# Moving the last batch's norm, router and choice from the end of attention into the first shared steps of the expert part

## The diff under test

The last batch's x update, norm, router, sigmoid and keeping of rows leave attention's end and go between the pieces of the first shared steps; its choice goes into the second, the tile list into the third. The first shared weights are loaded into a buffer that outlives the attention part (attention's qk, turned and rotated lie in it until then). The product waits for one third of the split weights at a time.

```diff
@@ Core
+        self.early_loaded = [self.sem(f"early_loaded_{q}") for q in range(3)]
@@ attention_part, memory
-        qk, turned, rotated = sb("qk", [P, 2, 2 * D]), sb("turned", [P, 2, 2 * D]), sb("rotated", [P, 2, 2 * D])
+        qk, turned, rotated = (c.early[:, n].rearrange("p (u n) -> p u n", u=2) for n in range(3))
@@ attention_part, sync
+                sp.wait_ge(rot_done, NT * B)
+                for q in range(3):
+                    sp.dma_start(c.early[:, q], a["experts"][0][:, q]).then_inc(c.early_loaded[q], 16)
@@ attention_part, gpsimd
-                norm.invert(pool, B - 1)
@@ attention_part, tensor
-                ds.rank(pe, B - 2, sc_ps[:, 3, 0:NT * E])
-                next_by_feature(B - 1, False)
-                route(B - 1)
@@ attention_part, scalar
-                modulate(B - 1)
-                act.wait_ge(logits_kept, B)
-                ds.probabilities(act, B - 1)
@@ attention_part, vector
                 gate_rows(B - 1)
-                update_x(B - 1)
-                moments(B - 1)
-                normalise(B - 1)
-                ds.place_tokens(dve, B - 2, sc_ps[:, 3, 0:NT * E])
-                keep_logits(B - 1)
@@ silu_experts_part, sync
-                for q in range(PARTS):
-                    load_weights(0, q, a["experts"][0])
+                sp.dma_start(router_w[:], a["router_w"].rearrange("(k p) e -> p k e", p=P)).then_inc(router_loaded, 16)
+                sp.dma_start(router_bias[:], a["L1_ffn_routing_bias"].unsqueeze(0).broadcast_to([P, E])
+                             ).then_inc(router_loaded, 16)
@@ silu_experts_part, gpsimd
+                norm.invert(pool, 0)
                 LATE = 3
@@ silu_experts_part, tensor
+                def last_by_feature():
+                    pe.wait_ge(ds.placed, B - 1)
+                    pe.wait_ge(xn_done, 1)
+                    transposes(nc.tensor, c, tp_ps, last_rows).then_inc(xT_done, 1)
+
+                def route_last():
+                    pe.wait_ge(router_loaded, 32)
+                    pe.wait_ge(next_done, 1)
+                    for t in range(NT):
+                        for k in range(KC):
+                            last = nc.tensor.matmul(route_ps[:, t * E:(t + 1) * E], c.hT[:, k, B - 1, t * P:(t + 1) * P],
+                                                    router_w[:, k, :], start=k == 0, stop=k == KC - 1)
+                    last.then_inc(logits_done, 1)
+
+                def beside_first(i):
+                    if i == 1:
+                        ds.rank(pe, B - 2, rank_ps)
+
+                def beside_second(i):
+                    if i == 1:
+                        route_last()
+                        ds.make_rows(pe, B - 1, 0, tp_ps[:, 1, :])
+                    elif i == 3:
+                        pe.wait_ge(ds.rows_kept, 2 * B - 1)
+                        ds.make_rows(pe, B - 1, 1, tp_ps[:, 1, :])
+
                 def count_tokens():
 
+                    pe.wait_ge(ds.rows_kept, 2 * B)
...
-                def step(n, base, sets):
-
-                    pe.wait_ge(w_split, PARTS * sets)
+                def step(n, base, sets, beside=None):
+
+                    pe.wait_ge(w_split, PARTS * (sets - 1) + 1)
                     pe.wait_ge(h_split, n + 1)
                     for i in range(IC):
                         if i >= 2:
 
                             pe.wait_ge(gu_done, base + i - 1)
+                            pe.wait_ge(w_split, PARTS * (sets - 1) + 2)
...
+                        if beside is not None:
+                            beside(i)
+                    pe.wait_ge(w_split, PARTS * sets)
                     pe.wait_ge(down_read, n + 1)
...
+                step(0, 0, 1, beside_first)
+                last_by_feature()
+                step(1, IC, 1, beside_second)
                 count_tokens()
-                step(0, 0, 1)
+                with pe.Fori(2, BEFORE) as n:
+                    step(n, n * IC, 1)
                 pe.wait_ge(ds.placed, B)
                 pe.wait_ge(listed, 1)
-                for half in range(2):
-                    ds.make_rows(pe, B - 1, half, tp_ps[:, half, :])
-                with pe.Fori(1, BEFORE) as n:
-                    step(n, n * IC, 1)
-                pe.wait_ge(ds.rows_kept, 2 * B)
@@ silu_experts_part, scalar
+                def modulate_last():
+                    act.wait_ge(xT_done, 1)
+                    for k in range(KC):
+                        last = nc.scalar.activation(c.hT[:, k, B - 1, :], tp_ps[:, k, :], ACT.Identity,
+                                                    bias=c.mod[:, 1, SB, k, B - 1:B], scale=c.mod[:, 1, CB, k, B - 1:B])
+                    last.then_inc(next_done, 1)
+
+                def beside_second(i):
+                    if i == 1:
+                        ds.keep_rows(act, B - 1, 0, tp_ps[:, 1, :])
+                        act.wait_ge(logits_kept, 1)
+                        ds.probabilities(act, B - 1)
+                    elif i == 3:
+                        ds.keep_rows(act, B - 1, 1, tp_ps[:, 1, :])
...
                 step(0, 0, 1)
-                for half in range(2):
-                    ds.keep_rows(act, B - 1, half, tp_ps[:, half, :])
-                with act.Fori(1, BEFORE - 1) as n:
+                modulate_last()
+                step(1, IC, 2, beside=beside_second)
+                with act.Fori(2, BEFORE - 1) as n:
                     step(n, n * IC, n + 1)
@@ silu_experts_part, vector
+                def update_last():
+                    nc.vector.tensor_tensor(c.x[:, B - 1], c.x[:, B - 1], last_rows, ALU.add).then_inc(last_added, 1)
+
+                def beside_step_0(i):
+                    if i == 0:
+                        dve.wait_ge(last_added, 1)
+                        norm.gather(lambda t: c.x[:, B - 1, t, :])
+                        norm.aggregate(dve, 0)
+                    elif i == 1:
+                        ds.place_tokens(dve, B - 2, rank_ps)
+                    elif i == 2:
+                        norm.apply(dve, 0, last_rows, lambda t: c.x[:, B - 1, t, :], xn_done)
+
+                def beside_step_1(i):
+                    if i == 1:
+                        dve.wait_ge(logits_done, 1)
+                        nc.vector.tensor_tensor(c.logits[:, B - 1], route_ps.rearrange("p (t e) -> p t e", t=NT),
+                                                router_bias[:].unsqueeze(1).broadcast_to([P, NT, E]),
+                                                ALU.add).then_inc(logits_kept, 1)
+                    elif i == 2:
+                        ds.choose(dve, B - 1)
+
+                def beside_step_2(i):
+                    if i == 0:
+                        list_tiles()
...
-                ds.choose(dve, B - 1)
                 rest_of_h(0, 0)
                 for q in range(PARTS):
                     split_weight_rests(0, q, 0)
+                update_last()
+                products(0, 0, 1, beside=beside_step_0)
+                dve.wait_ge(c.constants, 64)
+                add_shared(0, 0)
+                products(1, IC, 2, beside=beside_step_1)
+                add_shared(1, 1)
                 ds.place_tokens(dve, B - 1, rank_ps)
-                list_tiles()
-                dve.wait_ge(c.constants, 64)
-                with dve.Fori(0, BEFORE - 1) as b:
-                    products(b, b * IC, b + 1)
-                    add_shared(b, b)
+                products(2, 2 * IC, 3, beside=beside_step_2)
+                add_shared(2, 2)
+                products(3, 3 * IC, 4)
+                add_shared(3, 3)
                 products(BEFORE - 1, (BEFORE - 1) * IC, None, 1)
@@ program
             c.end_part()
+            c.early = ctx.enter_context(nc.sbuf_tensor("early", [P, 3, 4 * D], F32, side="right"))
```

More of the change, by code:

```diff
@@ L1387, in load, with attention_part @@
         sp.dma_start(self.router_w[:], a["router_w"].rearrange("(k p) e -> p k e", p=P)).then_inc(self.loaded, 16)
-def attention_part(c, tables, ds, w_qk, w_v, w_o):
+def attention_part(c, a, tables, ds, w_qk, w_v, w_o):
     nc = c.nc
@@ L2119, in sb @@
             return c.sb("e1_" + name, shape, dt, ctx)
-        raw, w = sb("raw", [P, PARTS, CHUNK]), sb("w", [P, 2, 2, PARTS, CHUNK], F32R)
+        raw = c.early
+        w = sb("w", [P, 2, 2, PARTS, CHUNK], F32R)
         h_parts, hidden = sb("h_parts", [P, 2, KC, S], F32R), sb("hidden", [P, 2, IC, S], F32R)
@@ L2132, in silu_experts_part @@
         pads = sb("pads", [P, E], I32)
+        eps, router_w, router_bias = sb("eps", [P, NT]), sb("router_w", [P, KC, E]), sb("router_bias", [P, E])
+        norm = Norm(c, ctx, "e1_norm", eps[:])
+        last_rows = c.hT_store[:, B - 1].rearrange("p k s -> p (k s)").rearrange("p (t d) -> p t d", d=D)
         of_tile = sb("of_tile", [P, TILES, E])
@@ L2139, in silu_experts_part @@
         tile_e, tile_shift = sb("tile_e", [P, TILES]), sb("tile_shift", [P, TILES])
-        over = gu_silu[:, 2 * S:2 * S + E * RUNGS].rearrange("p (e k) -> p e k", e=E)
```

(44 more changed lines are left out.)

## The computation

```python
x = x + ga * _L1_attn_ref(h, ...)                 # attention
h = _layernorm(x, axis=-1) * (1 + cb) + sb        # norm and modulation
x = x + gb * _L1_ffn_ref(h, ...)                  # experts

def _L1_ffn_ref(x, ...):
    shared = jax.nn.silu(xt @ sg_w.T) * (xt @ su_w.T) @ sd_w.T
    logits = xt @ router_w.T + routing_bias
    probs = jax.nn.sigmoid(logits)
    topk_p, topk_idx = jax.lax.top_k(probs, TOP_K)          # 2 of 8 experts
    topk_p = topk_p / jnp.sum(topk_p, axis=-1, keepdims=True)
    ...
    h = jax.nn.silu(g) * u                                  # each chosen expert
    ...
    return (shared + routed).reshape(orig_shape)
```

## The kernel as it stood

| | before |
|---|---|
| time, median of 3 runs (lowest to highest) | 1639.29 us (1638.04 to 1639.85) |
| profiled execution: its time, its span | 1638.98 us, 1637.2 us |
| TensorE busy, whole span | 1479.5 us, 90% |
| VectorE busy / ScalarE busy, whole span | 1139.5 us, 70% / 930.2 us, 57% |
| TensorE busy, granted clock from 1110 to 1115 us | 1.09 of 5 us, 0.50 |
| from 1115 to 1120 us | 3.40 of 5 us, 0.50 |
| from 1120 to 1125 us | 1.05 of 5 us, 0.50 |
| from 1125 to 1130 us | 1.45 of 5 us, 0.50 |
| from 1130 to 1136 us | 3.52 of 6 us, 0.51 |
| from 1144 to 1160 us | 16.00 of 16 us, 1.00 |

### Profiler output for the unedited kernel

One profiled execution on the slowest core, in us unless ns is written; L12 is line 12 of the kernel. 1 busy time (PEld: TensorE's weight loads), 2 busy tenths in 40 slices (PEclk: granted clock), 3 DMA queues, 4 the chain that ended last, 5 costly groups with the idle time before them and its releaser, 6 DMA issues. The chain is left out here.

```text
span 1637.2 us, 29233 instructions
## 1 busy us (share of the span) xinstructions
PE 1479.5 (90%) x10406; PEld 1182.1 (72%) x10406; DVE 1139.5 (70%) x2334; ACT 930.2 (57%) x1172; POOL 416.1 (25%) x413
## 2 busy tenths in 40 slices
PE   6899999869999977889989989875999999999998
PEld 4788888757788764445445545444889999999987
DVE  4577777568788785575685675545557878787868
ACT  2566665435555534775575575652337777777752
POOL 1122322330010021222143233222213333333330
PEclk9899999979999997999999899896999999999999
DMA  7000000210000000400000000003227888888864
GB/s 271 1 1 0 0 0 0 78 41 1 0 0 0 0 26 1 157 2 1 4 25 18 15 25 18 18 21 137 82 85 210 235 233 234 232 235 230 236 161 154
DMA packets 65455, 130.51 MB, mean 80 GB/s; under 512 B 8249, under 2 KB 38754, under 8 KB 64866
## 3 DMA queue, kind: packets, MB, share of 16 engines
q1 hardware_dynamic: 51074, 110.37, 21.4%
q0 software_dynamic: 14304, 19.15, 5.7%
HBM read 97.50 MB, written 32.00 MB: 79 GB/s over the span
## 5 line engine op out<-in xcount | busy, mean ns | idle before, releaser
L1821 ACT ACTIVATE at_wide<-at_sc_ps 128x2048 f32<-128x2048 f32 x128 | 240.5, 1879 | 121.8 <-PE at_sc_ps L1657 120.2
L2270 POOL DMA_INDIRECT sums<-e_y,e_row_ids x78 | 121.6, 1559 | 249.3 <-ACT e_y L2425 237.4
L52 PE MATMUL e_gate_ps<-e_h_parts,e_w 128*128 128x256 f32 (+1 forms) x1128 | 177.0, 304 | 7.5 <-DVE e_w L2479 4.0
L2479 DVE TENSOR_TENSOR e_w<-e_raw,e_w 128x1024 fp32r<-128x1024 f32 x123 | 147.3, 1223 | 44.2 <-ACT e_w L2378 44.2
L52 PE MATMUL e_up_ps<-e_h_parts,e_w 128*128 128x256 f32 (+1 forms) x1128 | 175.3, 303 | 0.0
L52 PEld LDWEIGHTS e_gate_ps<-e_h_parts,e_w 128*128 128x128 f32 x1128 | 155.4, 194 | 15.3 <-DVE e_w L2479 4.1
L52 PEld LDWEIGHTS e_up_ps<-e_h_parts,e_w 128*128 128x128 f32 x1128 | 155.5, 193 | 7.7
L1671 PE MATMUL at_o_ps<-at_wide,at_v_ones 128*32 128x512 f32 x1024 | 143.0, 631 | 0.0
L2378 ACT ACTIVATE e_w<-e_raw 128x1024 fp32r<-128x1024 f32 x123 | 125.3, 1048 | 7.2 <-DMA e_raw<-in_experts 7.2
L2335 PE MATMUL e_down_ps<-e_w,e_hidden 128*128 128x256 f32 x936 | 127.9, 286 | 1.3 <-DVE e_hidden L2528 1.3
L1657 PE MATMUL at_sc_ps<-at_qT,at_kT 32*128 32x512 f32 x1024 | 97.4, 455 | 32.2 <-ACT at_wide L1821 29.9
(11 more groups left out here) (351 smaller groups left out, 2754.6 us busy)
## 6 DMA issues: line engine op xcount, KB each, us to landing
e_raw<-in_experts SPq DMA_DIRECT2D x123, 512.0 KB
e_rows_in<-slots SPq DMA_DIRECT2D x39, 272.0 KB
sums<-shared SPq DMA_DIRECT2D x17, 256.0 KB
x<-in_L_attn_x SPq DMA_DIRECT2D x8, 512.0 KB, 9.4
gate<-gates SPq DMA_DIRECT2D x4, 1024.0 KB
slots<-shared SPq DMA_DIRECT2D x15, 272.0 KB
out<-x SPq DMA_DIRECT2D x7, 512.0 KB, 2.9
e_sums<-sums SPq DMA_DIRECT2D x4, 512.0 KB, 4.3
```

The costliest lines, as they stand in the source:

```text
L52: last = pe.matmul(out, left(i), right(j), start=n == 0, stop=n == len(steps) - 1)
L1821: nc.scalar.activation(wide[:, u % 2, :], sc_ps[:].rearrange("p n s -> p (n s)"), ACT.Sigmoid, scale=float(HD) ** -0.5).then_inc(sig_done, 1)
L2270: pool.indirect_dma_start(c.sums_dram[:, :], bass.IndirectOffsetOnAxis(ap=row_ids[:, j % 2, t:t + 1], axis=0), y[:, j % 2, t, :], None, co ...
L2479: nc.vector.tensor_tensor(w[:, buf, REST, q], raw[:, q], w[:, buf, HEAD, q].bitcast(F32), ALU.subtract).then_inc(w_split, 1)
```

## Expected

TensorE was taken to wait 26.1 us for a serial chain between attention and the first shared product; 20.1 - 3.8 - 3.2 - 0.5 = 12.6 us, taken as 12, gave 1627.3 us, range 1623.5 to 1632.5 us.

## Timing with the edit

New time over old: 0.9915, so faster.

| | before | after |
|---|---|---|
| time, median (lowest to highest) | 1638.99 us (1638.04 to 1639.85, 4 runs) | 1624.46 us (1624.25 to 1627.3, 4 runs) |
| ratio to before, 95% interval | | 0.9915 [0.9898, 0.9933] |
| profiled execution: time, span | 1638.98 us, 1637.2 us | 1624.6 us, 1622.9 us |
| TensorE busy | 1479.5 us, 90% | 1473.0 us, 91% |
| VectorE busy | 1139.5 us, 70% | 1139.6 us, 70% |

The kernel is 0.85% faster. VectorE's busy time is the same: its work was moved, not saved. ScalarE's grew by 2.4 us, about what the two added switches of its function table take (2 x 1.28 us).

What follows compares the result with a forecast made beforehand.

Steps and rivals of the forecast that it cites:

- The first product 20.1 us earlier: Between attention's end and the first shared product: the 26.1 us wait shrinks, and the product starts at 1112.4, 20.1 us earlier.
- The weights already in SBUF when the part begins: At the part boundary: no weight load is left to wait for, and the product starts after the first third, at 1112.4.
- 3.8 us of new work between shared products: TensorE in the shared steps: router at half of 3.58 us, plus 2 us for transposes, rankings and counts, given back.
- 3.2 us of waiting for the choice: Second shared step: the 4.0 us choice precedes the last hidden piece; one down-product piece covers it, leaving about 3.2 us.
- The table switch and the list, 0.5 us together: ScalarE's table switch to sigmoid and back in the second step, tile list in the third: nearly hidden, 0.5 us.
- The late list as the way to a loss: Before the first tile: list, pads, rows and weights arrive late and TensorE waits, about 1645 us; slower given 0.03.
- The sum: Whole change: 20.1 - 3.8 - 3.2 - 0.5 = 12.6 us gained, of which 12 were taken.
- other friction: Whole kernel: a little reserve for unnamed costs, by taking 12 us of gain instead of the summed 12.6 us.

## Review

### Why the prediction was right

Predicted were 1627.3 us in a range of 1623.5 to 1632.5 us, and faster; measured 1624.46 us, and 1625.82 us when the same kernel was run again beside its variants. The main cause is the one named: a serial chain of small operations in front of the expert part's first product was moved beside products that TensorE is busy with. From the last operation common to both kernels to the first shared product 26.0 us passed before and 5.8 us after. That is 20.2 us of TensorE's waiting and low-clock work taken away; 7.3 us were given back in the five shared steps, 12.9 us stayed. With only x, norm, router and sigmoid put back in attention, 13.9 us of the lead and 4.5 us of what was given back went, so this part carries 9.4 of the 12.9 us by these profiles, and 8.4 of 13.3 us by the medians of the times.

- **The first product 20.1 us earlier.** Right: 20.2 us by distance from the last common operation, 19.9 us by the trace's own time; in second profiles of both kernels the distances were 26.3 and 5.8 us. One reading behind it was wrong, without effect on the sum: the tile list was counted among the operations ahead of the first product, but in the kernel before VectorE made it from 1133.1 to 1137.4 us, behind the start of that product at 1132.5 us.
- **The weights already in SBUF when the part begins.** Right in kind. With the weights loaded after the boundary the product came 3.04 us later (4.18 us of load, then split). The early load alone, put into the kernel before, brought 0.85 us of lead and a time ratio of 0.9989 [0.9977, 1.0], since there VectorE was at the choice when the weights arrived. Most of the load's worth exists only once the choice is out of the way. The other half of this step, a product that starts after the first third of the weights instead of all three, was not tested alone.
- **3.8 us of new work between shared products.** About right: some 3.5 us. In the second step the router and both halves of the row transposes made gate and up products 2.5 us longer, the ranking of the batch before took about 0.4 us in the first step, and counts and ranking about 0.6 us ahead of the third. The last batch's transposes cost nothing net: they take the place that the row transposes had in the kernel before. The first step as a whole became 1.15 us longer in the compared profiles, as the clock was at 0.50 for some 4.8 us from its start instead of some 3.4 us. That part varies from one execution to the next: from first product to first down product it was 12.60 and 13.27 us in two profiles of before, 13.75 and 12.99 us in two of the change.
- **3.2 us of waiting for the choice.** Right in cause, too large in size: 2.12 us in the profile. One piece of the down product (some 1.4 us) was expected to cover the choice; when it began, at 1148.6 us, TensorE still had 2.3 us of down product in front of it. With the choice one step later TensorE waited nothing there, and the kernel took 1621.92 us against 1625.82 us for the change on the same chip. What the step missed is that such a wait can lower the clock: in a second profile of the same kernel it fell to 0.50 behind a wait of 2.01 us, which cost 3.0 us. In that execution wait and clock together cost 5.0 us, more than the 3.2 us that were set for them.
- **The table switch and the list, 0.5 us together.** The list cost about 0.4 us in the third step. The switch wasn't free: by the lines of the trace it holds up the silu that VectorE needs ahead of the choice and adds about 1.1 us to the wait above. That wait was 1.05 us with router and sigmoid back in attention, where no switch stood in the step, and 2.12 us with them in the step. A kernel with the switches alone taken out was not run. "ScalarE activation tables: per-element evaluation and per-set limits" of the Trainium skill, section "What a function is on this engine", gives 1283 ns for one load between functions of different sets; the trace agrees, with 1.28 us for each of two.
- **The late list as the way to a loss.** It was forecast to come 29 us later and some 40 us ahead of the first tile, and did: 29.1 and 39.8 us. The loss didn't come true. The queue that reads the first tile's rows waited 23.5 us for scattered rows after list and pads were done; with the list another step later it still waited 6.6 us. The list isn't on the path.
- **The sum.** The terms gave 12.6 us and the compared profiles show 12.9 us up to the first tile. That they agree so closely is in part luck: the wait for the choice was smaller than its term, the clock's part in the first step stood in no term, and with second profiles of both kernels the same stretch gives between 10.3 and 13.8 us, largely by the clock. The measured time is 14.5 us lower, and 13.3 us in the repetition. Of the rest up to 14.5 us, 1.25 us is a longer stretch at the low clock in the first tile of that one execution of before; a second profile of before lacked it. The point was set at 12 us "for other friction", 0.6 us below the sum, and that reserve wasn't needed in either measurement.

### What to carry to other kernels

Where the busiest engine stands still at the seam of two parts, list the serial operations there by engine and ask for each which product needs it first; what nothing needs until later goes beside products, and the prediction is the shortened chain less what the busy engine now does itself. Within a step, place the moved work behind the last thing that the busy engine still waits for: the choice ahead of the last hidden piece made TensorE wait 2.1 us, the same choice early in the next step made it wait for nothing. A load at the end of a chain of waits may have a second chain nearly as long beside it, so move the longer chain first and test the parts alone.

### What the runs showed of the hardware

- TensorE's granted clock fell after a wait of only 2.0 us in one execution (1.00 before, then 0.50 for nearly 7 us, from about 1152.7 us on) and not after one of 2.12 us at the same place in another profile of this kernel, nor after one of 2.00 us with the weights loaded later. The matmuls behind it ran at half speed (six of a gate product in 2.91 us instead of 1.52 us), which cost 3.0 us.
- At the start of the first tile, behind 2.2 to 2.7 us without matmuls, the clock was low in all eight profiles, but for stretches of different length: TensorE's distance from the first to the second tile's transposes was 8.5 us in one profile of before and 7.1 to 7.7 us in the other seven. A difference of 1 to 3 us between two profiles should be looked up in the clock before it is given to a change.
